# Attention over an adjacency matrix: the combining of the next pair's query parts is put earlier on GpSimd, and the high and low products of one piece are put in one loop

**Profiler page.** One profiled execution on the slowest core, in us unless ns is written; L12 is line 12 of the kernel. 1 busy time (PEld: TensorE's weight loads), 2 busy tenths in 40 slices (PEclk: granted clock), 3 DMA queues, 4 the chain that ended last, 5 costly groups with the idle time before them and its releaser, 6 DMA issues.

```text
span 742.7 us, 14680 instructions
## 1 busy us (share of the span) xinstructions
PE 697.0 (94%) x4799; PEld 474.0 (64%) x4799; DVE 608.4 (82%) x1297; ACT 436.8 (59%) x732; POOL 417.1 (56%) x421
## 2 busy tenths in 40 slices
PE   5769998999999999999998979999899999999988
PEld 4445543667666666766665756666566667666776
DVE  4879977979797979888886959787888879797896
ACT  3879464675656565656555554656566465656530
POOL 1655401665566656564746546573847465654667
PEclk8799999999999999999999999999999999999999
DMA  8368659988889988898978979899899989998672
GB/s 262 124 194 253 181 137 263 239 256 238 237 235 237 230 225 234 215 229 225 215 201 210 231 208 244 223 213 226 237 240 227 231 209 259 218 223 213 176 184 72
DMA packets 93244, 161.06 MB, mean 217 GB/s; under 512 B 20976, under 2 KB 41840, under 8 KB 93168
## 3 DMA queue, kind: packets, MB, share of 16 engines
q1 hardware_dynamic: 68432, 126.41, 64.6%
q10 hardware_dynamic: 24736, 33.72, 18.2%
HBM read 80.35 MB, written 8.39 MB: 119 GB/s over the span
## 4 chain that ended last, share of the span: by engine, by line
PE 35%; SPq 23%; DMA 23%; DVE 8%; issue 5%; POOL 2%; ACT 1%; ACTq 1%; DVEq 0%; POOLq 0%
SPq L406 20%; PE bank L1388 20%; PE bank L1449 15%; DMA xT<-rows 13%; DMA out_y<-xy 6%; SPq L358 2%; DMA g_pair<-g_scratch 2%; DVE rows L1068 2%; DVE rows L1041 1%; DVE stats L986 1%; DMA rows<-in_x 1%; DVE top L1077 1%; DVE top L1004 1%; DMA rows<-in_adj 1%; POOL wT L598 1%
## 5 line engine op out<-in xcount | busy, mean ns | idle before, releaser
L598 POOL TENSOR_TENSOR wT<-xT,wT 128x512 f16<-128x512 f32 x233 | 268.4, 1163 | 227.6 <-ACT wT L758 224.1
L1388 PE MATMUL bank<-v_sb,wT 128*128 128x256 f16 x2796 | 343.9, 273 | 5.7 <-POOL wT L598 5.4
L1449 PE MATMUL bank<-top,a_op 128*128 128x512 f16 x1344 | 331.4, 379 | 13.7 <-DVE rows L1019 8.9
L1388 PEld LDWEIGHTS bank<-v_sb,wT 128*128 128x128 f16 x2796 | 272.8, 98 | 88.4 <-POOL wT L598 7.4
L758 ACT CAST wT<-xT 128x512 f16<-128x512 f32 x233 | 139.5, 611 | 130.6 <-PE bank L1388 74.7
L1449 PEld LDWEIGHTS bank<-top,a_op 128*128 128x128 f16 x1344 | 129.9, 98 | 125.8 <-DVE rows L1019 12.5
L729 ACT ACTIVATE rows<-rows,exp_bias,exp_scale 128x1024 f32<-128x1024 f32 x128 | 158.7, 1240 | 62.8 <-issue 32.4
L1041 DVE CUSTOM_DVE_ANT_0 rows<-bank,rows 128x512 f32<-128x512 f32 x256 | 173.6, 681 | 12.1 <-PE bank L1449 3.1
L1068 DVE STREAM_TRANSPOSE rows<-rows 128x1024 f32<-128x1024 f32 x128 | 158.1, 1238 | 1.7 <-ACT rows L729 1.7
L1026 DVE SCALAR_TENSOR_TENSOR rows<-rows,adj_scale,bank 128x512 f32<-128x512 f32 x64 | 47.7, 745 | 36.8 <-PE bank L1449 36.8
L1019 DVE SCALAR_TENSOR_TENSOR rows<-rows,adj_scale,bank 128x512 f32<-128x512 f32 x64 | 47.5, 743 | 36.4 <-DMA rows<-in_adj 19.6
(11 more groups left out here) (114 smaller groups left out, 481.1 us busy)
## 6 DMA issues: line engine op xcount, KB each, us to landing
rows<-in_adj SPq DMA_DIRECT2D x128, 512.0 KB, 5.8
xT<-rows SPq DMA_DIRECT2D x488, 64.0 KB, 3.9
xT<-rows ACTq DMA_DIRECT2D x488, 64.0 KB, 4.2
rows<-in_x SPq DMA_DIRECT2D x8, 512.0 KB, 5.7
xy<-in_x SPq DMA_DIRECT2D x32, 128.0 KB, 4.5
g_scratch<-xT SPq DMA_DIRECT2D x16, 256.0 KB, 3.0
g_pair<-g_scratch SPq DMA_DIRECT2D x15, 256.0 KB, 6.7
out_y<-xy SPq DMA_DIRECT2D x30, 128.0 KB, 5.2
```

What stands on the lines that cost most here:

```text
L598: nc.gpsimd.tensor_tensor(split_piece(m, 1), exchanged(m), split_piece(m, 0), ALU.subtract).then_inc(split_lo, 1)
L1388: return nc.tensor.matmul(out_ap, stationary, moving, start=first, stop=last)
L1449: last = nc.tensor.matmul(ps[:], s, mv, start=first and k == 0, stop=k == 2, skip_group_check=True)
```

**Starting point.**

| what | before |
|---|---|
| device time, median of 3 runs | 744.39 us (741.72 to 746.45) |
| the profiled execution: its own time, its span | 744.39 us, 742.7 us |
| PE, PEld busy | 697.0 us (94%), 474.0 us (64%) |
| DVE busy | 608.4 us (82%) |
| ACT busy | 436.8 us (59%) |
| POOL busy | 417.1 us (56%) |
| granted TensorE clock, mean | 0.984 |
| share of q1, q10 in the 16 DMA engines' span | 64.6%, 18.2% |

**Reference program.**

```
h = relu(layernorm(x))                      # x: 4096 x 256
q, k, v = h @ Wq.T + bq, h @ Wk.T + bk, h @ Wv.T + bv
a = q @ k.T / sqrt(256) + adj + adj         # adj: 4096 x 4096
out = x + softmax(a, axis=-1) @ v
```

**Patch.**

`query_sums` of the next pair moves on GpSimd from behind the fourth `low` of the period n % 4 == 1 to behind its first. `query_low` part 1 moves from behind the first `low` to behind the third in the period n % 4 == 3, and `query_low` part 0 and `add_bias` move ahead of the fourth `low`. On ScalarE `high_query` moves ahead of the last `high` of its period. In `weigh`, TensorE waits once for a piece's low half (which is written after its high half) and then issues the 12 matmuls, grouped by block instead of first all high and then all low.

```diff
@@ GpSimd
             def period(n):
                 p = n // QUADS
                 low(4 * (n - WEIGH_LAG) + 1)
-                if n % QUADS == 3 and p + 1 < PAIRS:
-                    query_low(p + 1, 1)
+                if n % QUADS == 1 and p + 1 < PAIRS:
+                    query_sums(p + 1)
                 low(4 * (n - WEIGH_LAG) + 2)
                 low(4 * (n - WEIGH_LAG) + 3)
-                low(4 * (n - WEIGH_LAG) + 4)
-                if n % QUADS == 1 and p + 1 < PAIRS:
-                    query_sums(p + 1)
-                if n % QUADS == 2 and p + 1 < PAIRS:
-                    query_low(p + 1, 0)
+                if n % QUADS in (2, 3) and p + 1 < PAIRS:
+                    query_low(p + 1, n % QUADS - 2)
                 if n % QUADS in (2, 3) and p < PAIRS:
                     add_bias(2 * p + n % QUADS - 2)
+                low(4 * (n - WEIGH_LAG) + 4)
@@ ScalarE
                     h_for_bias(2 * p + n % QUADS - 1)
-                high(m + 5)
                 if n % QUADS == 2 and p + 1 < PAIRS:
                     high_query(p + 1)
+                high(m + 5)
@@ TensorE, weigh
                 m = 4 * u + part
-                if m < LATE:
-                    pe.wait_ge(split_hi, m + 1)
-                else:
-                    pe.wait_ge(split_hi_late, m - LATE + 1)
-                for k in range(KT):
-                    block = 4 * part + k
-                    kt = half * BLOCKS + block
-                    w_hi = piece(m)[:, k, 0]
-                    matmul(o_ps[t][:, 0:D], w_hi, v_sb[:, kt, 0], half == 0 and block == 0, False)
-                    matmul(o_ps[t][:, 0:D], w_hi, v_sb[:, kt, 1], False, False)
                 pe.wait_ge(split_lo, m + 1)
                 for k in range(KT):
                     block = 4 * part + k
                     kt = half * BLOCKS + block
-                    w_lo = piece(m)[:, k, 1]
+                    w_hi, w_lo = piece(m)[:, k, 0], piece(m)[:, k, 1]
+                    matmul(o_ps[t][:, 0:D], w_hi, v_sb[:, kt, 0], half == 0 and block == 0, False)
+                    matmul(o_ps[t][:, 0:D], w_hi, v_sb[:, kt, 1], False, False)
                     last = matmul(o_ps[t][:, 0:D], w_lo, v_sb[:, kt, 0], False,
                                   half == 1 and block == BLOCKS - 1)
                 last.then_inc(weighed, 1)
```

**Predicted.** The prediction took TensorE to bound the kernel; 14 us for waits behind the `g_pair` load plus one for the last pieces made it slower, to 759 us, range 751 to 776, with 0.86 for slower by over 1%.

**Effect.** Change in run time: +1.1%.

| | before | after |
|---|---|---|
| median of 22 runs | 742.32 us (736.04 to 752.37) | 751.42 us (743.23 to 758.46) |
| ratio to before, 95% interval | | 1.0113, 1.0087 to 1.014 |
| the profiled execution: time, span | 744.39 us, 742.7 us | 744.88 us, 743.1 us |

The kernel became 1.1% slower, some 8.4 us. Ratios and their intervals leave out slow executions, so they are not quite the ratios of the medians of all runs (those two medians differ by 9.1 us). The executions of either kernel spread over 15 to 16 us, and the two profiled ones happen to lie in the upper half of the spread before and near the lower end of it after: their spans differ by 0.4 us. So the profile shows where waits stand and how many there are, and only the ratios of many runs tell what they cost.

A forecast was written before the change was run, and what follows sets the result against it.

The forecast's parts named there:

- That TensorE bounds the kernel and loses only short waits: Whole kernel: TensorE's matmuls follow each other without a gap, and it loses only short waits, 1.54 us in one pair.
- The new loop order should give nothing, and in steady state the low halves are written well ahead: TensorE's weighing of pieces: matmuls stay the same in number and kind, no gain; GpSimd's low halves come early enough.
- the first step: TensorE's 12 matmuls of a piece: same number and kind, so regrouping them should give nothing.
- the last pieces: End of the kernel: high products no longer start ahead of the low half, one more us.
- The wait for `g_pair`: GpSimd, now before three low halves: TensorE stands until the load lands, plus 1.9 us of combining and 1.2 us.
- Every pair: Each pair gets a TensorE wait behind the load; 13 pairs at 0.5 to 2 us if SyncE's times follow TensorE.
- the first handover: First pair change: load issued at 145.38 us, low half ready at 155.2 against TensorE's start at 152.86, 2.3 us wait.
- a floor of the loss: If SyncE's times stayed: handover moved forward 11.9 us, less 1.54 us and waits for score rows, 8 to 10 us.
- 14 us as the sum: All pairs' handovers: TensorE's waits behind the load on the path, together 14 us, before one more for the last pieces.
- The way to no slowdown: SyncE issues the load earlier, low halves stay ahead, short waits vanish: 740 us; a result within 1% had chance 0.09.

**Why the prediction was partly wrong.**

The kernel came out 1.1% slower (8.4 us), because TensorE now waits for a piece's low half before all 12 of its matmuls instead of before the last four. With the old wait put back, and all the rest of the change kept, it took 742.01 us and a ratio of 0.9948 (0.9906 to 0.999) to the kernel before, against 1.0113 (1.0087 to 1.014): that one edit is worth 1.7%. In kernels with every combination of the change's other two parts (the combining of the query parts before three low halves on GpSimd, and the other moves on GpSimd and ScalarE) it cost 0.4%, 0.9%, 1.6% and 1.7%, 1.1% on average. (A piece is the operand of 12 matmuls on TensorE; eight of them need only its high half, which ScalarE writes, and four its low half, which GpSimd writes later. The kernel scores in 64 periods of 1,024 keys and weighs four pieces of earlier scores in each, and four periods work one pair of query tiles.)

**That TensorE bounds the kernel and loses only short waits** held: its busy time is 697.0 us before and 697.4 after, so the loss is in waits alone.

**"The new loop order should give nothing, and in steady state the low halves are written well ahead"** was right of the order: 12 matmuls that wait for nothing take 1.31 us in either grouping (no run has the new grouping without the merged wait). It was the first step that failed, because it was also applied to the wait that moved with the order; only 1 us was set down for that, at the last pieces. The low halves were not always ahead: with the merged wait as the only change, TensorE waited for them 11 times, 15.1 us in all, against 5 times and 5.4 us, and with nothing changed on GpSimd. The one microsecond for the last pieces is there: from the start of the last period with scores (63) to the end pass 53.9 to 54.3 us in the profiles of the four kernels with the old wait and 54.8 to 55.2 in the four with the merged one. The first pieces give 0.7 to 1.4 us more: from period 6 to period 8 the merged wait alone shows 18.9 us where the kernel before has 18.1, and the whole change shows 22.7 where it has 22.0 without the merged wait. The larger part lies between. The old program let eight matmuls, 0.87 us (12 of them take 1.31), run while GpSimd was late, so a low half late by less than that cost nothing, and one late by more cost 0.87 us less (0.88 us in the two handovers compared in the timelines). From period 8 to the start of period 63 the profiles show 4 or 5 waits of over 0.25 us for a low half in the four kernels with the old wait and 6 to 9 with the merged one, and that stretch took 546.7 us on average against 552.5. In two of the four with the merged wait this stretch also has one wait of 2.1 to 2.3 us behind which TensorE's granted clock stood at 1.2 instead of 2.4 GHz (in one of them 12 matmuls then took 2.50 us instead of 1.47), and none of the four with the old one has that; it is a part of the difference. With the averages of all three (0.8 us at the last pieces, 1.0 at the first, 5.8 between) that is 7.6 us, near the 1.1% of the averaged ratios (8.4 us). These are single executions of each kernel, and such a stretch alone varies by 8 us among the four with the old wait: the terms say where, the ratios say how much.

**The wait for `g_pair` (the load of the next pair's query operand, which GpSimd now awaits ahead of three low halves)** was forecast as a mechanism, and it came: in the changed kernel the low half of the third piece follows the load, and TensorE waits 0.2 to 1.5 us for it in seven of 13 pairs. "Every pair" was too many, and the first handover, priced at 2.3 us, has no such wait, as TensorE comes to it later, behind the long wait before the first piece (period 8 starts at 141.4 us); with the early combining and the merged wait alone period 8 starts at 138.0 us, and TensorE waits 1.35 us there. But the mechanism was priced wrongly. The forecast had the whole lost lead of TensorE over SyncE, 8 to 10 us, as a floor of the loss, and 14 us as the sum; this is the term that made the sum too large. With the early combining alone on the kernel before, the lead fell by 7 us (25.0 to 31.8 us from the last load's issue to period 60) and the time didn't move: 743.83 us, ratio 0.9998 (0.996 to 1.0036). The floor rested on SyncE's times staying as they were, and in the profiled execution they came sooner. A lead that one engine holds over another is no time on the path: it is worth something only where it covers a wait that comes later. What the early combining does cost shows only with the merged wait: the whole change has a ratio of 1.0113, and 1.0018 (0.9986 to 1.0051) with only the combining put back to its old place. The reading that fits both is that it makes low halves late, and that the merged wait exposes the lateness.

**The other moves on GpSimd and ScalarE** (`query_low` and `add_bias` ahead of the fourth low half, `high_query` ahead of the last `high`) were left out of the sum. They bring a wait before the first piece, of 3.5 us by themselves and 4.8 us with the merged wait, and yet with them alone the kernel took 0.9930 (0.9879 to 0.9982) of the time before. That wait is made up: in that profile, periods 8 to 63 took 543.7 us against 552.1. So they cost nothing that the runs show; whether they gain anything isn't shown (by the medians of all runs they don't, on average). Which of the moved operations makes up for the wait wasn't tried, so that stays open, as does why SyncE's chain runs sooner when TensorE's lead is smaller.

**The way to no slowdown** (the load issued earlier, the low halves ahead, the short waits gone, 740 us) is near in time to what all the change but the merged wait does: 742.01 us, where the kernel before took 746.52 in the same job. Its mechanism came in part: from period 8 to 63 that profile has no wait of over 0.25 us for score rows, but still four for low halves, 6.4 us in all.

So the sign was right, and the measured 751.42 us lies just within 751 to 776, but the 14 us of the sum stood on the wrong part of the change, so that the time came near the range's lower end is luck. The sum as the runs give it: 0.4 to 1.7% for the merged wait, depending on the rest of the program, and no loss for the rest (0.9948, 0.9906 to 0.999, without the merged wait).

**What to carry to other kernels.**

Where an engine consumes parts of an operand that become ready one after the other, keep a wait for each part, and put the work that needs only the early part first: those eight matmuls cost nothing in the steady state and cover up to 0.87 us of a late producer each time it is late. Before pricing a wait that moves in one engine's program, look at what the consumer may still do while it waits. And when a change has several parts and runs spread by 2%, run the combinations: one part left out showed the early combining as the cause, one part alone showed it as free, and only all the combinations showed that the merged wait costs and that the early combining makes it dearer.

**What the runs showed of the hardware.**

After the wait of 4.84 us before the first piece, TensorE's granted clock stood at its lower level, 1.2 instead of 2.4 GHz, from 131.0 to 134.4 us, and the 12 matmuls took 2.72 us instead of 1.47. The windows of the changed kernel (columns: busy time of each engine, granted clock, DMA share, GB/s):

```profile
126.00:131.00 5.00, 0.58 (x3) 0.09 (x1) 3.51 (x8) 5.00 (x11) 2.69 (x3) 1.00 0.97 289
131.00:134.40 3.40, 2.98 (x14) 1.93 (x15) 0.00 (x0) 2.12 (x5) 3.40 (x4) 0.51 0.97 232
134.40:140.00 5.60, 5.60 (x39) 3.74 (x38) 4.64 (x8) 0.98 (x2) 4.25 (x5) 0.99 0.61 201
```

So this wait cost more than itself. The wait of 3.80 us in one pair of the kernel with the earlier load was followed by such a stretch too, at 598 us, and so were the waits of 3.45 us before the first piece in the two kernels with the moved orders and the old wait. Shorter waits did both: behind one of 2.27 us (the early combining and the merged wait alone) the granted clock was 0.50 from 318.4 to 321.8 us, and behind one of 2.48 us (the merged wait alone) it stayed at 1.00. The Trainium skill, "TensorE: Matmul & The Clock Gate", Part 1, describes this clock gate, with half rate after idleness; the granted clock here agrees (0.51 in the stretch above).

Matmuls of 256 columns followed each other at 109 ns (12 in 1.31 us) and those of 512 at 216 ns (six in 1.30 us), whatever weights stood before them: repeating the high half as weights in two matmuls running saved nothing in either loop order. The same page, Part 2, section "Back-to-back issue gap", has columns by 2.4 GHz plus 2.5 ns for an isolated matmul, which gives 109 and 216 ns and agrees; its 131 ns for a sustained stream of 512 columns isn't what this stream shows, and the measurement decides.
